# First expert group of each feed-forward stage prepared inside the last attention batch and the last state-space batch

## The chip, the cores and the metric

One core of one Trainium2 chip. The metric is device time in microseconds (us) of one execution. Engines: TensorE (PE, its weight loads as PEld), VectorE (DVE), ScalarE (ACT), GpSimd (POOL), and SyncE (SP), which only issues DMAs here. Every engine runs its own instructions in their written order and waits on counting semaphores (`wait_ge`); whoever produces something counts a semaphore up (`then_inc`).

## The reference

Input `Q` is 8 batches x 1024 tokens x 128 channels, float32. Four residual stages follow one another:

```python
x = x + attention(layernorm(x), rot_w, scale, bias)      # one head, rotated q/k/v, softmax, output normalised per row
x = x + ffn(layernorm(x), gate_w, gate_b, ...)           # 1 shared + 8 routed experts, top 2 by softmax gate
x = x + state_space(layernorm(x), W_in, conv_w, ...)     # 4 heads, convolution, scan over the tokens, gate, W_out
x = x + ffn(layernorm(x), gate_w, gate_b, ...)           # the same expert weights again
```

In `ffn`, the gate is `probs = softmax(x @ gate_w + gate_b)`, of which the two largest are kept as shares `cw`; every expert is `silu(a) * b` of one 128 -> 256 projection, followed by a 128 -> 128 projection, and the routed ones are weighted with their share.

## The kernel before

All 8192 tokens stay in on-chip memory as `X`, 64 tiles of 128 tokens. The four stages run one after the other.

**Attention** takes one batch (8 tiles, t = 0 to 7) at a time. For each tile PE transposes the exponentials of tile t, computes the scores of tile t + 2 and weighs the values of tile t - 1 (`attend` on PE); DVE takes the row maximum (L1304) and copies results out (`o_copy`), ACT takes the exponential (L567) and copies the transposed tile (L576). The last batch is written out apart (`attend(B - 1, True)`), the middle ones are a loop. At the end of each half batch the results are normalised (`norm_1` on DVE, `norm_power` on POOL, `norm_2` on DVE) and added to `X`.

**Experts** (`experts(k)`, k = 0 and 1) takes groups of 4 tiles (512 tokens), 16 groups a stage, 9 experts a group (p = 0 is the shared one). Preparing a group is a chain over the engines: rows are normalised (`rows` on DVE L1394 to L1403, `power` on POOL L391, `rows_3` on DVE L1407, `rows` on ACT L603), transposed on PE (`rows_t`, L948), copied twice by ACT (L610, L614), their rounding remainder formed on POOL (`rows_lo`, L397); PE computes the gate's logits (`gate`, L955), DVE runs 20 small dependent steps on them (`gate`, steps n = 0 to 19, L1419 to L1464, with one tanh by ACT, L618, between), PE transposes the shares (`gate_t`, L963), ACT copies them twice (L625, L626), and SP writes them to DRAM (L304) and reads them back broadcast to all partitions (L308, four DMAs into `cwB`). A step of an expert is then: 6 matmuls (`hidden`), `silu` on ACT (L636), `multiply` on DVE (L1476), `weigh` by the broadcast share on DVE (L1491), `high` on ACT (L645), `low` on POOL (L405), 3 matmuls (`output`). `hidden` runs three experts ahead: `hidden(g0, -3)` is expert 0 of the first group, `-2` expert 1, `-1` expert 2, and the same numbers go for `silu`, `multiply` and `weigh`. The steps of the groups to come (g + 1, g + 2) are woven into each group. Only the first two groups of each stage are prepared in the open, ahead of the group loop: this is the run of calls at the head of `experts(k)` on each engine.

**State space** takes one batch of 8 tiles at a time, t = 0 to 7 (`sequence`), the last one again written out. Each tile is a short chain: DVE builds the decays (`decay_scan`, L1644), the part from the state (`from_state`, L1658), the mixed matrix (`mixed`, L1651), takes convolution taps (`tap`, L1629, L1632), the next state (`next_state`, L1667), adds the finished tile to `X` (`leave`, L1684) and gates (`gated`, L1674); PE projects the tile ahead (`rows_in`, L1090), computes state (L1134) and inner part (`intra`, L1120 and L1124), and turns and projects the finished tile (`turn`, `leave`, L1140 to L1146).

The scratch memory `AF` is laid out three times, once for each kind of stage, and the parts overlap between stages; `cwB`, `sil`, `gw` belong to the experts, `Pr`, `PT`, `Osb`, `vf` to attention, `dB`, `bcv`, `xT2` and others to the state space. PE's results lie in 8 banks of PSUM, `PS[:, 0]` to `PS[:, 7]`. Before, the gate's intermediate values lie partly in PSUM (`lgp`), partly in `lgs`.

## Time and profile before

| | us |
|---|---|
| median of 3 runs | 1604.18 |
| lowest and highest | 1602.01, 1605.13 |
| the profiled execution, whole | 1605.83 |
| its span (what the profile's rows cover) | 1604.0 |

In the span the stages lie as follows: attention to about 348 us, experts 0 to about 737, state space to about 1217, experts 1 to the end. A row of a timeline reads: start, duration, engine, line of the kernel, operation, what it writes and reads, and in brackets how long the engine stood idle before it and what ended that. A row of the windows gives, for a stretch, the busy time and count of each engine, and the clock that TensorE was granted (1.00 is 2.4 GHz, 0.50 is 1.2 GHz).

### The profile page before, as it was taken

The numbers are of one execution on the slowest core, as the hardware profiler recorded it, in microseconds if no ns is written. First come the engines' busy times: TensorE is split into PE (matmuls) and PEld (weight loads), VectorE is DVE, ScalarE is ACT, GpSimd is POOL, SyncE is SP. The second block draws the span as 40 slices with busy tenths as digits, with TensorE's granted clock in tenths as the row PEclk, the third lists the DMA queues.
The fourth block names the chain that finished last, engine by engine and source line by source line (L and its number), as shares of the span: only waits on it lengthen the run. The fifth ranks groups of instructions, "written<-read, shape, count | busy, mean of one in ns | idle before, by whom it ended". The sixth has DMA issues, their size and how long they took to land. (4 is left out here: it accounts for less than half of the span.)

```text
span 1604.0 us, 28542 instructions
## 1 busy us (share of the span) xinstructions
PE 1463.1 (91%) x7834; PEld 1209.6 (75%) x7834; DVE 1128.0 (70%) x3200; ACT 905.3 (56%) x1773; POOL 750.8 (47%) x802
## 2 busy tenths in 40 slices
PE   2999999979999999996899999999997999999998
PEld 1888888877777777774787887887885777777776
DVE  3677676757777777765476777677675777777775
ACT  1555555546666766664454554455434666666675
POOL 1030110015666666662345455455554666666665
PEclk8999999988999999997799999999998999999999
DMA  5000000003312321230111011011101322332232
GB/s 166 5 1 0 0 0 0 0 1 106 106 60 99 106 103 56 105 106 1 54 54 54 1 54 53 1 54 54 54 1 54 113 83 100 115 119 73 105 119 73
DMA packets 42264, 96.44 MB, mean 60 GB/s; under 512 B 4500, under 2 KB 24395, under 8 KB 41163
## 3 DMA queue, kind: packets, MB, share of 16 engines
q1 hardware_dynamic: 38108, 93.21, 16.7%
q10 hardware_dynamic: 4078, 2.33, 0.5%
q8 instruction: 32, 0.52, 0.1%
q14 instruction: 46, 0.37, 0.1%
HBM read 90.68 MB, written 4.85 MB: 60 GB/s over the span
## 5 line engine op out<-in xcount | busy, mean ns | idle before, releaser
L405 POOL TENSOR_TENSOR kl<-AF,kh 128x512 fp32r<-128x512 f32 x288 | 371.2, 1289 | 219.8 <-ACT kh L645 219.8
L1476 DVE SCALAR_TENSOR_TENSOR PS<-PS,b1n,AF 128x512 f32<-128x512 f32 x256 | 194.1, 758 | 111.6 <-ACT AF L636 107.3
L636 ACT ACTIVATE AF<-PS,b1n 128x512 f32<-128x512 f32 x288 | 197.2, 685 | 102.2 <-PE PS L279 102.1
L277 PE MATMUL PS<-AR,w1h 128*128 128x512 f32 x576 | 236.0, 410 | 14.6 <-DVE AF L1491 14.3
L279 PE MATMUL PS<-AR,w1l 128*128 128x512 f32 x576 | 229.5, 398 | 0.0
L278 PE MATMUL PS<-AR,w1h 128*128 128x512 f32 x576 | 228.7, 397 | 0.0
L645 ACT ACTIVATE kh<-AF 128x512 fp32r<-128x512 f32 x288 | 181.3, 630 | 51.8 <-PE PS L279 44.8
L1491 DVE TENSOR_TENSOR AF<-PS,AF 128x512 f32<-128x512 f32 x256 | 176.9, 691 | 13.0 <-DMA AF<-cw_rows 2.4
L277 PEld LDWEIGHTS PS<-AR,w1h 128*128 128x128 f32 x576 | 109.6, 190 | 61.8 <-DVE AF L1491 37.5
L1090 PE MATMUL PS<-wt,AF 128*128 128x256 f32 x512 | 139.5, 421 | 0.0
L279 PEld LDWEIGHTS PS<-AR,w1l 128*128 128x128 f32 x576 | 109.5, 190 | 26.1
L278 PEld LDWEIGHTS PS<-AR,w1h 128*128 128x128 f32 x576 | 109.9, 191 | 22.3
L906 PEld LDWEIGHTS PS<-AF 128*128 128x128 f32 x1024 | 122.8, 192 | 3.9
L277 PE MATMUL PS<-kh,w2h 128*128 128x512 f32 x288 | 121.7, 422 | 3.5 <-POOL kl L405 3.4
L906 PE MATMUL PS<-AF 128*128 128x128 f32 x1024 | 124.4, 275 | 0.0
L567 ACT ACTIVATE AF<-PS,nbias 128x1024 f32<-128x1024 f32 x64 | 71.3, 1115 | 89.7 <-DVE nbias L1308 89.7
L1304 DVE TENSOR_REDUCE nmx<-PS 128x1 f32<-128x1024 f32 x64 | 78.4, 1224 | 56.0 <-PE PS L279 54.9
L1090 PEld LDWEIGHTS PS<-wt,AF 128*128 128x128 f32 x512 | 103.7, 213 | 14.8 <-issue 1.0
L279 PE MATMUL PS<-kh,w2l 128*128 128x512 f32 x288 | 113.7, 395 | 0.0
L278 PE MATMUL PS<-kl,w2h 128*128 128x512 f32 x288 | 113.6, 394 | 0.0
L603 ACT ACTIVATE AF<-X,fnm,frs 128x128 f32 (+1 forms) x128 | 52.7, 482 | 96.4 <-DVE fnm L1407 96.4
L476 POOL TENSOR_TENSOR xD<-y,xD 128x256 f32<-128x256 f32 x56 | 40.7, 727 | 121.1 <-DVE y L1658 121.1
(250 smaller groups left out, 3146.7 us busy)
## 6 DMA issues: line engine op xcount, KB each, us to landing
AF<-cw_rows SPq DMA_DIRECT2D x128, 512.0 KB, 5.4
AF<-decay_rows SPq DMA_DIRECT2D x8, 2048.0 KB, 7.0
X<-in_L_attn_a_Q_dram SPq DMA_DIRECT2D x8, 512.0 KB, 3.7
out_dram<-X SPq DMA_DIRECT2D x16, 256.0 KB, 2.3
AF<-in_L_ffn_rw_dram ACTq DMA_DIRECT2D x1, 1024.0 KB
AF<-in_L_ffn_rw_dram ACTq DMA_DIRECT2D x1, 512.0 KB
cw_rows<-cwT SPq DMA_DIRECT2D x32, 16.0 KB
AF<-in_L_attn_b_W_in_dram ACTq DMA_DIRECT2D x1, 384.0 KB
```

The source lines that it names most:

```text
L277: pe.matmul(dst, ah, bh, start=start, stop=False)
L278: pe.matmul(dst, ah, bl, start=False, stop=False)
L279: return pe.matmul(dst, al, bh, start=False, stop=stop)
L405: pool.tensor_tensor(gl[:, o, :], gw[:, p % 3, :], fp(gh[:, o, :]), ALU.subtract).then_inc(s["f_lo"], 1)
L567: act.activation(Pr[:, t % 2, :], PS[:, 2 * (t % 2):2 * (t % 2) + 2, :], ACT.Exp, bias=nbias[:, t:t + 1], accum_out=lsum[:, t:t + 1]).then ...
L636: act.activation(sil[:, o, :], PS[:, 2 * o, :], ACT.Silu, bias=b1[:, ORD[p], 0:1]).then_inc(s["f_s"], 1)
L645: act.activation(gh[:, o, :], gw[:, p % 3, :], ACT.Copy).then_inc(s["f_hi"], 1)
L906: m = pe.matmul(PS[:, 6 + t % 2, 0:D], PT[:, t % 2, k * P:(k + 1) * P], vf[:, k, :], start=(k == 0), stop=(k == T - 1))
L1090: pe.matmul(PS[:, 2, 0:DI], xT2[:, par, c], wt[:, w, :], start=(w == 0), stop=(w == PAD))
L1304: dve.tensor_reduce(nmx[:, t:t + 1], PS[:, 2 * (t % 2):2 * (t % 2) + 2, :], AX.XY, ALU.max, negate=True).then_inc(s["a_nm"], 1)
L1476: m = dve.scalar_tensor_tensor(gw[:, 0, :] if p == 0 else h, h, b1[:, ORD[p], 1:2], sil[:, o, :], ALU.add, ALU.mult)
L1491: dve.tensor_tensor(gw[:, p % 3, :], PS[:, 2 * o + 1, :], cwB[:, par, e, :], ALU.mult).then_inc(s["f_w"], 1)
```

## The change

The preparation of group 0 of each expert stage moves into the last batch ahead of it; of group 1, only the row statistics and scaling. The helper functions are taken out of `experts` unchanged except for a bank or a buffer given as an argument, and are renamed with `e_`.

- Buffers: `AF` is laid out anew, so that `cwB` overlaps no buffer of attention and only `dB` of the state space (hence the new wait of SP); the scaled rows lie in `xn` and `xTf`, which the last batch no longer needs.
- Last attention batch: DVE takes the statistics of group 0 at t = 0 and of group 1 at t = 3, and 5 gate steps of group 0 at each of t = 4 to 7; ACT scales the rows at t = 1 and t = 4, copies the transposed rows at t = 3 and t = 6 and takes the tanh at t = 4; PE transposes the rows at t = 3, computes the logits at t = 4, and the first `hidden` ahead of the last `weigh`.
- Last state-space batch: the same at t = 0 to 7, the gate's transpose and ACT's copies of the shares included (t = 7), the first `hidden` ahead of the last `turn`.
- Early gate steps use `lgs` alone (on-chip memory in place of PSUM).
- At the head of `experts`, DVE does the last `norm_2` after its first `multiply`, and nine gate steps of group 1 stand between the first `weigh` and the third `multiply`.

The diff, cut to its core:

```diff
-        at[:] = [0, 0]
+        at[:] = [8 * S, 0]
         qh, ql = part(1, [S]), part(1, [S])
...
-        fxn = part(0, [G4, D])
-        fxf = part(0, [GT])
+        fxn = xn[:, 0:G4, :]
+        fxf = xTf[:, 0:GT]
...
             for g in range(NG):
+                if g < 2:
+                    sp_.wait_ge(s["m_L"], (B - 1 + g) * T)
                 shares_to_all(1, g, g % 2)
...
             def attend(b, last):
                 if not last:
                     rows_power(b + 1, "a")
+                else:
+                    e_power(0)
+                    e_power(1)
                 norm_power(b, 0)
+                if last:
+                    e_rows_lo(0, 0)
                 norm_power(b, 1)
...
+                if k == 0:
+                    e_shares_lo(g0 + 0)
+                e_low(g0 + 0, -1, 0)
+                e_rows_lo(g0 + 1, 1)
...
+                    if last and t == 0:
+                        e_power(NG)
+                    if last and t == 2:
+                        e_rows_lo(NG, 0)
+                    if last and t == 4:
+                        e_power(NG + 1)
+                    if last and t == T - 1:
+                        e_shares_lo(NG)
...
                     act.activation(PT[:, t % 2, :], PS[:, 4:6, :].rearrange("p a n -> p (a n)"),
                                    ACT.Copy).then_inc(s["a_ptc"], 1)
+                    if last and t == 1:
+                        e_rows(0, 0)
+                    if last and t == 3:
+                        e_rows_t(0, 5)
+                    if last and t == 4:
+                        e_rows(0, 1)
+                        e_gate(0)
+                    if last and t == 6:
+                        e_rows_high_first(0)
...
+                if k == 0:
+                    e_gate_t(g0 + 0, 3)
+                e_silu(g0 + 0, -3, 0)
+                e_rows_t(g0 + 1)
+                e_silu(g0 + 0, -2, 0)
+                e_rows_high(g0 + 1, 1)
+                e_high(g0 + 0, -1, 0)
+                e_gate(g0 + 1)
+                e_silu(g0 + 0, -1, 0)
...
                         channels(*follow(b, t, par)[:2])
+                    if last and t == 1:
+                        e_rows(1, NG)
+                    if last and t == 2:
+                        e_rows_t(NG, 1)
+                        e_rows_high_first(NG)
+                    if last and t == 4:
+                        e_gate(NG)
+                    if last and t == 5:
+                        e_rows(1, NG + 1)
+                    if last and t == T - 1:
+                        e_gate_t(NG, 0)
...
                     for k in range(T):
+                        if last and t == 4 and k == 4:
+                            pe.wait_ge(s["f_xf"], 1)
                         m = pe.transpose(PS[:, 4 + k // 4, (k % 4) * P:(k % 4 + 1) * P],
...
+                    if last and t == 4:
+                        pe.wait_ge(s["a_oc"], b * T + 2)
+                        e_gate(0, PS[:, 7, P:])
+                    if last and t == 6:
+                        pe.wait_ge(s["f_lg"], 1)
                     if t >= 1:
                         weigh(b, t - 1)
+                    if last and t == 3:
+                        pe.wait_ge(s["a_ptc"], b * T + t + 1)
+                        e_rows_t(0, 5)
                 if not last:
                     queries(b + 1)
+                else:
+                    pe.wait_ge(s["su_w"], 6)
+                    e_hidden(0, -3, 0)
                 weigh(b, T - 1)
...
                 if k == 0:
-                    pe.wait_ge(s["su_w"], 6)
-                    pe.wait_ge(s["a_x"], 2 * B)
+                    e_gate_t(g0 + 0, 0, 3)
+                    pe.wait_ge(s["a_oc"], B * T)
                 else:
                     pe.wait_ge(s["m_x"], NT)
...
+                e_rows_t(g0 + 1)
+                pe.wait_ge(s["f_ctc"], 2 * g0 + 2)
+                e_hidden(g0 + 0, -2, 0)
+                pe.wait_ge(s["su_fin"], k + 2)
+                e_gate(g0 + 1)
+                e_hidden(g0 + 0, -1, 0)
...
+                    if last and t == 2:
+                        e_rows_t(NG, 1)
+                    if last and t == 3:
+                        pe.wait_ge(s["f_xh"], NG + 1)
+                        e_gate(NG, PS[:, 1])
+                    if last and t == T - 1:
+                        e_gate_t(NG, 0, 0)
                     if t < T - 1:
                         state(b, t)
                     intra(b, t)
...
                 if last:
+                    pe.wait_ge(s["f_ctc"], 2 * NG + 2)
+                    e_hidden(NG, -3, 0)
                     turn(b * T + T - 1, T - 1)
...
+                lg = all_lg if early is None else {n: lgs[:, n] for n in range(12)}
+                logits = PS[:, 7, 0:G4 * NE] if early is None else early
+                ranks = rank_p if early is None else rank[:]
...
+                    if last and t == 0:
+                        e_rows(0, 0)
+                        e_rows_2(0)
+                    if last and t == 1:
+                        e_rows_3(0)
+                    if last and t == 3:
+                        e_rows(0, 1)
+                        e_rows_2(1)
+                    if last and t == 4:
+                        e_rows_3(1)
...
+                    if last and t >= 4:
+                        first_gate(5 * (t - 4))
...
-                gate(g0 + 0, 0, 0, GN + 1)
-                multiply(g0 + 0, -3, 0)
-                gate(g0 + 1, 1, 0, CUT)
-                multiply(g0 + 0, -2, 0)
-                weigh(g0 + 0, -2, 0, 0)
-                multiply(g0 + 0, -1, 0)
-                weigh(g0 + 0, -1, 0, 0)
...
+                e_multiply(g0 + 0, -3, 0)
+                if k == 0:
+                    norm_2(B - 1, 1)
+                    dve.wait_ge(s["a_x"], 2 * B)
+                else:
+                    dve.wait_ge(s["m_x"], NT)
+                e_multiply(g0 + 0, -2, 0)
+                e_gate(k, g0 + 1, 1, 0, 3)
+                e_weigh(k, g0 + 0, -2, 0, 0)
+                e_gate(k, g0 + 1, 1, 3, CUT)
+                e_multiply(g0 + 0, -1, 0)
+                e_weigh(k, g0 + 0, -1, 0, 0)
...
+                    if last and t == 0:
+                        e_rows(1, NG)
+                        e_rows_2(NG)
+                    if last and t == 1:
+                        e_rows_3(NG)
+                    if last and t == 4:
+                        e_rows(1, NG + 1)
+                        e_rows_2(NG + 1)
+                    if last and t == 5:
+                        e_rows_3(NG + 1)
+                    if last and t in (3, 4, 5, 6):
+                        e_gate(1, NG, 0, 5 * (t - 3), min(5 * (t - 2), GN + 1), PS[:, 1, 0:G4 * NE])
```

## Rows read from the trace of the kernel before

**Rows 1.** Page: busy time and share of each engine, then two costliest groups.
```profile
PE 1463.1 (91%) x7834; PEld 1209.6 (75%) x7834; DVE 1128.0 (70%) x3200; ACT 905.3 (56%) x1773; POOL 750.8 (47%) x802
...
L1476 DVE SCALAR_TENSOR_TENSOR PS<-PS,b1n,AF 128x512 f32<-128x512 f32 x256 | 194.1, 758 | 111.6 <-ACT AF L636 107.3
L636 ACT ACTIVATE AF<-PS,b1n 128x512 f32<-128x512 f32 x288 | 197.2, 685 | 102.2 <-PE PS L279 102.1
```

**Rows 2.** Windows: stretch, length, busy time (count) of each engine, clock, DMA.
```profile
325.00:345.00 20.00, 20.00 (x158) 19.02 (x157) 11.90 (x39) 10.72 (x16) 1.01 (x1) 1.00 0.00 1
...
347.95:355.30 7.35, 0.10 (x1) 0.00 (x0) 4.73 (x28) 0.60 (x2) 2.01 (x2) 0.64 0.00 0
355.30:373.70 18.40, 15.24 (x46) 11.57 (x47) 8.93 (x43) 9.46 (x19) 5.78 (x5) 0.50 0.19 55
...
1231.30:1241.00 9.70, 7.31 (x38) 5.88 (x37) 6.78 (x21) 5.11 (x9) 3.86 (x3) 1.00 0.60 220
```

**Rows 3.** Timeline, end of attention and head of experts 0.
```profile
344.31 3.74 PE L906 MATMUL PS<-AF 128*128 128x128 f32 x32
...
364.03 1.28 ACT L636 ACT_TABLE_LOAD   x1
...
367.13 0.59 ACT L625 ACTIVATE cwT<-PS 73x512 f32<-73x512 f32 x1 [1.07 <-PE PS L963]
...
373.50 0.69 DVE L1491 TENSOR_TENSOR AF<-PS,AF 128x512 f32<-128x512 f32 x1 [0.62 <-DMA AF<-cw_rows]
...
375.55 0.69 DVE L1491 TENSOR_TENSOR AF<-PS,AF 128x512 f32<-128x512 f32 x1
```

**Rows 4.** Timeline, end of the state space and head of experts 1.
```profile
1216.43 0.35 DVE L1684 SCALAR_TENSOR_TENSOR X<-PS,yrs,X 128x128 f32<-128x128 f32 x1 [1.06 <-PE PS L1146]
...
1237.68 0.69 DVE L1491 TENSOR_TENSOR AF<-PS,AF 128x512 f32<-128x512 f32 x1 [1.74 <-DMA AF<-cw_rows]
...
1239.13 0.69 DVE L1491 TENSOR_TENSOR AF<-PS,AF 128x512 f32<-128x512 f32 x1
```

**Rows 5.** Timeline: durations of preparing and of six hidden matmuls.
```profile
350.71 1.14 DVE L1340 SCALAR_TENSOR_TENSOR X<-AF,nrm,X 128x128 f32<-128x128 f32 x4
...
360.48 0.19 DVE L1419 TENSOR_TENSOR PS<-PS,bc 128x32 f32<-128x32 f32 x1
...
363.22 0.19 DVE L1447 TENSOR_TENSOR lgs<-lgs,PS 128x32 f32<-128x32 f32 x1
...
1216.82 0.87 DVE L1394 BATCH_NORM_STATS2 fst<-X 128x6 f32<-128x128 f32 x4
...
1218.24 0.17 DVE L1403 TENSOR_SCALAR fve<-fmv 128x4 f32<-128x4 f32 x1
...
1219.74 1.65 ACT L603 ACTIVATE AF<-X,fnm,frs 128x128 f32<-128x128 f32 x4 [4.18 <-DVE fnm L1407]
...
1231.50 0.96 PE L955 MATMUL PS<-gws,AF 128*128 128x8 f32 x8
...
1232.31 0.48 PE L277 MATMUL PS<-AR,w1h 128*128 128x512 f32 x1
...
1233.78 0.40 PE L277 MATMUL PS<-AR,w1h 128*128 128x512 f32 x1
```

**Rows 6.** Timeline: waits in the last state-space batch.
```profile
1180.88 0.70 PE L1109 MATMUL PS<-AF 128*128 128x256 f32 x2 [0.41 <-DVE AF L1667]
...
1193.63 0.49 PE L1101 MATMUL PS<-AF 128*128 128x128 f32 x2 [1.21 <-ACT AF L748]
...
1203.30 0.42 DVE L1667 TENSOR_TENSOR AF<-PS,hc 128x256 f32<-128x256 f32 x1 [1.38 <-PE PS L1134]
...
1212.65 0.70 PE L1120 MATMUL PS<-xD,mk 128*128 128x256 f32 x2 [0.55 <-POOL xD L476]
```

**Rows 7.** Timeline: a small DVE instruction beside one of POOL.
```profile
1191.00 0.68 DVE L1632 SCALAR_TENSOR_TENSOR AF<-tail,cw,AF 128x2 f32<-128x2 f32 x1
1191.05 0.61 POOL L462 TENSOR_TENSOR AF<-AF,dtv 128x256 f32<-128x256 f32 x1
```

More of the change, by code:

```diff
@@ L834, in _, with e_rows_t, e_gate @@
         def _(pe):
+            def e_rows_t(g, bank=6):
+                reached(pe, s["f_xh"], g)
+                for t in range(G4):
+                    pe.wait_ge(s["f_xn"], g * G4 + t + 1)
+                    m = pe.transpose(PS[:, bank, t * P:(t + 1) * P], fxn[:, t, :], ident)
+                m.then_inc(s["f_tr"], 1)
+            def e_gate(g, logits=PS[:, 7]):
+                pe.wait_ge(s["f_xf"], g + 1)
+                reached(pe, s["f_cw"], g)
+                for t in range(G4):
+                    m = pe.matmul(logits[:, t * NE:(t + 1) * NE], fxf[:, t * P:(t + 1) * P], gws[:],
+                                  start=True, stop=True)
+                m.then_inc(s["f_gl"], 1)
@@ new lines, in e_output @@
+            def e_output(g, p, par):
+                e, o = ORD[p], (par * NX + p) % 2
+                if p == 0:
+                    reached(pe, s["f_yc"], g)
+                    pe.wait_ge(s["f_c3"], g + 1)
+                    pe.matmul(PS[:, 4, :], b2r[:], cw3[:], start=True, stop=False)
+                pe.wait_ge(s["f_lo"], g * NX + p + 1)
+                mm3(pe, PS[:, 4, :], w2h[:, e, :], w2l[:, e, :], gh[:, o, :], gl[:, o, :],
+                    start=False, stop=(p == NX - 1)).then_inc(s["f_o"], 1)
```

642 lines of the change are left out of this document (296 added, 346 removed).

## The prediction, made before the changed kernel ran

> **What bounds the kernel now.** I began with the busy shares and the two costliest groups of the page: PE is busy 91% of the span, DVE 70% [rows 1], so over most of the time whatever takes PE's time sets the end. The windows then show where this does not hold. Inside attention PE is busy all the 20.00 us of a stretch of 20.00 us [rows 2]. Right behind the last attention batch it is busy 0.10 of 7.35 us, and for the next 18.40 us it works at a granted clock of 0.50, its lower level of 1.2 GHz [rows 2]. This is the open preparation of group 0 of experts 0. Nothing else runs then, so here the chain over the engines sets the time.
>
> The timeline measures both gaps from one fixed point to another. As the end point I take the third weighing step on DVE, `weigh(g0, -1)`, since from there on DVE's instructions are the same before and after, and group 0 runs at its usual pace. At the first boundary the last attention matmul run starts at 344.31 and ends at 348.05, and that step starts at 375.55 [rows 3]: 27.5 us. At the second, the last `leave` of the state space starts at 1216.43 and that step at 1239.13 [rows 4]: 22.7 us. The change can gain only in these 50 us. The rest of the expert stages keeps its instructions and their order.
>
> **What the moved work costs in the last attention batch.** PE is full there, so its added work counts one for one. Four row transposes take 0.5 us (no row at full clock shows them alone; eight logit matmuls take 0.96 [rows 5], so half). Logits take 0.96 us. Six hidden matmuls start at 1232.31 and the next lot at 1233.78 [rows 5]: 1.47 us. At t = 4 PE stands in front of its fifth transpose until ACT has copied the transposed rows; queued behind it are the scores, the weighing, and with them DVE's next maximum. That copy is as wide as the one of L625, 0.59 us [rows 3]; four transposes cover part of it. Bounds 0 and 0.6, taken 0.3. In all 3.2 us.
>
> DVE's and ACT's added work lies beside PE's: in those 20 us DVE is busy 11.90 and ACT 10.72 [rows 2]. DVE gets twice the statistics, 1216.82 to 1218.41, 1.6 us [rows 5], and 20 gate steps; twelve steps lie between 360.48 and 363.22 [rows 5], 0.23 us each, so 4.6. ACT gets twice 1.65 us [rows 5] and some copies. All this spreads over some 36 us, with over 8 us of room on either engine in each 20. ACT's tanh waits for DVE's third gate step, and DVE's gate waits for the weighing that PE does behind the logits; queued behind the tanh is the next exponential. I find this about 1 us ahead of PE's need. If that cover is gone, it costs PE an exponential or a copy, bounded by 0 and 2 us; taken 0. POOL is nearly idle (1.01 of 20 us), so the powers and the remainder that it gets are free.
>
> **The chain behind attention.** It starts when the last weighing ends, 348.05 + 3.2 = 351.25. Then follow: shares transposed 0.5, two ACT copies 1.1 (0.59 and a second one pipelined behind it), the table load 1.28 [rows 3], silu 0.69, multiply 0.76 [rows 1], the last `norm_2` on DVE 1.3 (its four updates are 1.14 [rows 5]), multiply 0.76, three gate steps 0.69, weigh 0.69 [rows 3], nine gate steps 2.05, multiply 0.76. That is 10.6, with four handovers between engines of about 0.1 each 11.0. So `weigh(g0, -1)` starts at about 362.3 where it started at 375.55: **13.2 us gained**. What hides the broadcast: from the end of the copy L625 (367.72) to the first weighing, released by the DMA at 373.50, 5.8 us pass [rows 3]; in the new order that copy ends at about 352.5, so the shares are there at 358.3 and the first weighing is due at 358.8. If the DMA is later, it costs one for one.
>
> **What the moved work costs in the last state-space batch.** Here the steps alternate between DVE and PE as the bound, so I go by tile.
> - t = 0: 1.6 us of statistics on DVE. In the next tile PE waits for DVE's next state (the row at 1180.88) [rows 6], so it passes through: 1.4 to 1.6, taken 1.5.
> - t = 1 and 2: ACT's 1.65 us of scaling [rows 5] stands before the square and the copy that PE's `leave` needs, 0.3 beyond its cover; row transposes 0.5. Together 0.8.
> - t = 2 and 3: POOL's remainder waits for ACT's two copies, and the next `carried` and `joined` are queued behind it; PE gets the logits, 0.96. In that tile PE waits 1.21 us for the convolution, which waits for DVE's taps (the row at 1193.63) [rows 6], so most of it is hidden: taken 0.1.
> - t = 4: statistics and five gate steps, 2.7 us on DVE, of which the 1.38 us hide that DVE idles in such a tile (the row at 1203.30) [rows 6]: 1.3.
> - t = 5: five steps and `rows_3`, 1.4, hidden by the same idle time; ACT's scaling 0.3.
> - t = 6: 1.15 us of gate steps ahead of a tile in which PE waits for POOL, and POOL for DVE (the row at 1212.65) [rows 6]: all of it, 1.15.
> - t = 7: the first hidden matmuls, 1.47, stand before `turn`, which had to wait for DVE's gating anyway for about 0.5: 0.9.
>
> The sum is 6.0 us. Its bounds: if PE's work alone counted, 3.4 less what falls into its waits, 2.5; if all of DVE's 8.1 (two statistics, 20 steps, two short ones) and the hidden matmuls counted, 9.6.
>
> One cost has no place in this list. Early gate steps read on-chip memory where they read PSUM before. A DVE instruction on three elements per partition took 0.68 us while POOL's L462 ran 0.61, and both ended together [rows 7]. The Trainium skill (GPSIMD Engine Reference, 8. Key points) says that POOL shares its memory interfaces with DVE and that DVE instructions with two inputs from on-chip memory contend; the row agrees. By that rule ten of the 20 steps could each wait for a POOL instruction, up to 0.6 us a step. I take nothing for it: behind `gated`, where the steps stand, POOL is mostly done with the next tile; the bounds above cover 3 us of it.
>
> **The chain behind the state space.** The last `leave` starts at 1216.43 + 6.0 = 1222.4. Then: leave 0.35 [rows 4], row transposes 0.5, the second hidden 1.47, silu 0.69, multiply 0.76, three steps 0.69, weigh 0.69, nine steps 2.05, multiply 0.76, handovers 0.3: 8.3. `weigh(g0, -1)` starts at 1230.7 where it started at 1239.13: **8.4 us gained**. Here the broadcast is issued some 9 us ahead of its use, so the 1.74 us that DVE waited for it [rows 4] go too. SP's new waits for `m_L` are over a tile or a batch before the shares exist. The other addresses in the scratch memory have no price in any row; taken as nothing, from -1 to +1.
>
> **Sum.** 13.2 + 8.4 = 21.6 us. The span becomes 1604.0 - 21.6 = 1582.4, the profiled execution 1584.2 by the same 1.83 around it; the median of the runs lies 1.65 below the profiled execution, so 1604.18 - 21.6 = **1582.6**.
>
> **The rivals.**
> - *The state-space batch pays double*: each hand-over in the wrong order (ACT's scaling before the square, POOL's remainder before `carried`) stalls its queue, and the 6 us become 12. For it: every engine there is in use, POOL and ACT in the chain [rows 6]. Against: idle time stands in most tiles. 1588.6. Chance 0.16.
> - *The clock falls in the first boundary as it did*: PE is idle there in pieces between 352 and 363. In the slow stretch 46 matmuls took 15.24 us, 0.33 each; in the fast one 38 took 7.31, 0.19 [rows 2]. Some 30 matmuls at the low rate cost 4 us: 1586.7. For it: the fall after 7.35 nearly idle us. Against: in 1231.30 to 1241.00 PE was busy 7.31 of 9.70 us, with a gap, and kept 1.00 [rows 2]; by my chain it is busy about 7.8 of 11.8 us. Chance 0.08. The Trainium skill (TensorE: Matmul & The Clock Gate, Part 4: PE-mode transpose) adds that transposes do not count as activity in the same way, which would make it likelier; no run here shows that.
> - *Slower*: the low clock, once caught at the new boundary, lasts on into the groups. The price is 0.14 us a matmul; from (21.6 + 3.2) / 0.14 = 177 matmuls, 20 expert steps, the change loses. At 200 matmuls a boundary: 1582.6 + 56 = 1638. Against: before, the clock rose as soon as the matmuls followed one another. Chance 0.04, slower by other ways 0.01.
> - *It does not do what it says*: the lead of group 0 is given back in groups 0 to 2, because group 2 and the broadcasts follow a clock of their own: 1604. Against: their waits are on counts of the same chain, and no DMA but the broadcast enters. Chance 0.05.
>
> **How the numbers follow.** My forecast has 0.66. The two bounds of the state-space batch (2.5 and 9.6) and of the attention stalls (0 to 2) put the gain between 16 and 25, and the runs spread by 1.5 about their median: 1577 to 1590, which takes in the first two rivals. Measuring can tell 0.2%, 3.2 us, from no change. Faster: 0.66 + 0.16 + 0.08 = 0.90; same 0.05; slower 0.05.
>
> **What would show it.** Right: PE's last attention run ends near 351; the third L1491 of experts 0 starts some 14 us after the last attention matmul run; clock 1.00 over both boundaries; the last `leave` of the state space starts about 6 us later, counted from the start of its batch. Wrong: a table load that delays the exponentials, brackets of more than 1 us before the transposes L918 in the last batch, waits for DMA at the first weighings, or a lead that shrinks between group 0 and group 3.

## The result, and the profile after

The kernel after takes 1581.33 us (median of 4 runs, 1580.75 to 1582.67), the kernel before in the same comparison 1603.92 (4 runs, 1602.01 to 1605.13). The ratio is 0.9861, with a 95% interval of 0.9844 to 0.9879: 22.6 us faster. Forecast were 21.6 us less, 1582.6. The profiled execution took 1580.75 us, its span is 1578.9.

The page of after, against [rows 1]: busy shares, the granted clock in 40 slices (tenths), and the group of the weighing (L1365), of which busy time, mean ns and idle time before it are given; then the same group (L1491) on the page of before.

```profile
PE 1453.8 (92%) x7834; PEld 1201.4 (76%) x7834; DVE 1126.9 (71%) x3200; ACT 904.5 (57%) x1773; POOL 753.4 (48%) x802
...
PEclk9999999999999999996899999999999999999999
...
L1365 DVE TENSOR_TENSOR AF<-PS,AF 128x512 f32<-128x512 f32 x256 | 176.8, 691 | 10.6
```

```profile
L1491 DVE TENSOR_TENSOR AF<-PS,AF 128x512 f32<-128x512 f32 x256 | 176.9, 691 | 13.0 <-DMA AF<-cw_rows 2.4
```

Nothing in these totals would tell where 22 us went: nearly the same instructions run in a shorter span. Only the clock's mean (0.974 against 0.959) and the weighing, which has lost the DMA among its releasers (2.4 us before), point to the boundaries. The windows there (sums of busy time of PE, PEld, DVE, ACT and POOL, then the granted clock, the DMA share and GB/s), against [rows 2]: the last attention batch, the first boundary from the end of attention to the second weighing of group 0, and the second boundary from the last `leave` to the same weighing.

```profile
325.00:345.00 20.00, 19.75 (x160) 18.74 (x158) 13.53 (x52) 12.93 (x21) 3.29 (x3) 1.00 0.01 2
348.57:358.80 10.23, 8.51 (x41) 5.97 (x39) 7.40 (x30) 7.14 (x12) 6.08 (x5) 1.00 0.56 207
1205.26:1214.00 8.74, 7.51 (x38) 5.94 (x38) 6.09 (x21) 4.47 (x9) 3.79 (x3) 1.00 0.40 157
```

Inside attention PE is as full as it was, DVE and ACT have taken in the moved work (DVE 11.90 to 13.53, ACT 10.72 to 12.93). Behind it PE is now busy 8.51 of 10.23 us at a granted clock of 1.00, where it had been busy 0.10 of 7.35 and then at 0.50.

The timeline of the first boundary, against [rows 3]:

```profile
331.29 0.66 PE L1025 MATMUL PS<-mk,AF 128*128 128x128 f32 x4 [0.25 <-ACT xTf L536]
...
346.62 1.95 PE L1011 MATMUL PS<-AF 128*128 128x128 f32 x16
...
348.40 0.60 PE L888 MATMUL PS<-mk,cwt 128*73 128x128 f32 x4
...
349.04 0.59 ACT L556 ACTIVATE cwT<-PS 73x512 f32<-73x512 f32 x1 [4.38 <-PE PS L888]
...
350.13 1.28 ACT L567 ACT_TABLE_LOAD   x1
...
352.15 0.75 DVE L1350 SCALAR_TENSOR_TENSOR AF<-PS,b1n,AF 128x512 f32<-128x512 f32 x1 [2.14 <-ACT AF L567]
...
353.00 1.14 DVE L1548 SCALAR_TENSOR_TENSOR X<-AF,nrm,X 128x128 f32<-128x128 f32 x4
...
354.18 0.76 DVE L1350 SCALAR_TENSOR_TENSOR PS<-PS,b1n,AF 128x512 f32<-128x512 f32 x1
...
355.40 0.68 DVE L1365 TENSOR_TENSOR AF<-PS,AF 128x512 f32<-128x512 f32 x1
...
357.93 0.75 DVE L1350 SCALAR_TENSOR_TENSOR PS<-PS,b1n,AF 128x512 f32<-128x512 f32 x1
...
358.79 0.69 DVE L1365 TENSOR_TENSOR AF<-PS,AF 128x512 f32<-128x512 f32 x1
...
360.87 0.69 DVE L1365 TENSOR_TENSOR AF<-PS,AF 128x512 f32<-128x512 f32 x1
...
374.12 0.69 DVE L1365 TENSOR_TENSOR AF<-PS,AF 128x512 f32<-128x512 f32 x1
```

`row_max` of tile 2 of the last batch and the eighth weighing in the kernel before, and that `row_max` in the kernel after:

```profile
319.63 1.23 DVE L1304 TENSOR_REDUCE nmx<-PS 128x1 f32<-128x1024 f32 x1 [1.36 <-PE PS L279]
...
390.86 0.69 DVE L1491 TENSOR_TENSOR AF<-PS,AF 128x512 f32<-128x512 f32 x1
```

```profile
316.92 1.23 DVE L1512 TENSOR_REDUCE nmx<-PS 128x1 f32<-128x1024 f32 x1 [1.36 <-PE PS L279]
```

The last attention matmul ends at 346.62 + 1.95 = 348.57, and `weigh(g0, -1)` starts at 358.79. (I call the weighings by their rows, so `weigh(g0, -2)` is the first and `weigh(g0, -1)` the second; the prediction calls the latter the third, for expert 0 has none.) Before, the points were 348.05 and 375.55. The two executions don't share a clock: `row_max` of tile 2 of the last batch, ahead of anything that was changed, starts at 319.63 before and at 316.92 after, so 2.71 us of the difference arose earlier and are not the change's. (The run before_fill below is the kernel before up to the end of attention, and there the same instruction starts at 316.71: two executions of the same instructions differ that much.) On the time axis of before attention ends at 351.28, 3.23 later than it did, and the weighing starts at 361.50: **14.05 us gained**. At the eighth weighing of the stage the two kernels are still 16.74 us apart (390.86 and 374.12): 14.03 and those 2.71. The lead is kept.

The last state-space batch: `gated` of tiles 0 and 1, the last `leave`, and the two weighings behind it, against [rows 4]; then `gated` of tile 0 in the kernel before.

```profile
1157.84 0.42 DVE L1746 TENSOR_TENSOR yb<-PS,AF 128x256 f32<-128x256 f32 x1 [0.58 <-PE PS L1169]
...
1165.37 0.42 DVE L1746 TENSOR_TENSOR yb<-PS,AF 128x256 f32<-128x256 f32 x1
...
1205.26 0.35 DVE L1756 SCALAR_TENSOR_TENSOR X<-PS,yrs,X 128x128 f32<-128x128 f32 x1 [1.77 <-PE PS L1191]
...
1209.77 0.69 DVE L1365 TENSOR_TENSOR AF<-PS,AF 128x512 f32<-128x512 f32 x1
...
1213.15 0.69 DVE L1365 TENSOR_TENSOR AF<-PS,AF 128x512 f32<-128x512 f32 x1
```

```profile
1174.77 0.42 DVE L1674 TENSOR_TENSOR yb<-PS,AF 128x256 f32<-128x256 f32 x1 [0.58 <-PE PS L1124]
```

From `gated` of tile 0 to the last `leave` there are 47.42 us; before, 1174.77 to 1216.43, 41.66. The batch costs 5.76 more. From that `leave` to `weigh(g0, -1)` there are 7.89 us instead of 22.70. That is 14.81 less, and **9.05 us gained** with the batch. Here too the lead is kept: the eighth weighing follows `weigh(g0, -1)` after 15.33 us, before after 15.44. Between the boundaries, from the eighth weighing of experts 0 to the last batch's first `gated`, 783.72 us pass, before 783.91. Both boundaries together gain 23.1, by the medians 22.6.

### The profile page after: what moved, and what is told of

It reads as the page before. It is cut to its first block and busy times, and to the rows that moved or that the text cites. A ratio compares the mean times of both kernels' runs of the same rounds, so it can differ in the third digit from the quotient of the medians.

```text
span 1578.9 us, 28545 instructions
## 1 busy us (share of the span) xinstructions
PE 1453.8 (92%) x7834; PEld 1201.4 (76%) x7834; DVE 1126.9 (71%) x3200; ACT 904.5 (57%) x1773; POOL 753.4 (48%) x802
## 5 line engine op out<-in xcount | busy, mean ns | idle before, releaser
L1365 DVE TENSOR_TENSOR AF<-PS,AF 128x512 f32<-128x512 f32 x256 | 176.8, 691 | 10.6
L529 ACT ACTIVATE xn<-X,fnm,frs 128x128 f32 (+1 forms) x128 | 52.7, 482 | 81.4 <-DVE fnm L1276 81.4
```

The costliest lines, as they stand in the source:

```text
L1365: dve.tensor_tensor(gw[:, p % 3, :], PS[:, 2 * o + 1, :], cwB[:, par, e, :], ALU.mult).then_inc(s["f_w"], 1)
```

## The experiments

All are compared with the kernel before, run on the same chip in the same lot. Each time is a median, with the ratio to before and its 95% interval. The medians of before were 1603.92 beside the kernel after and 1603.37, 1603.02 and 1603.75 in the three lots of experiments, so the lots lie within 0.9 us of each other.

### One side at a time

The first kernel is the one after with the open preparation of experts 1 put back, the second the one after with that of experts 0 put back:

```diff
-                    if last and t == 0:            # state space: and all other early calls
+                    if EARLY[1] and last and t == 0:
...
-                    if last and t == 0:            # attention: and all other early calls
+                    if EARLY[0] and last and t == 0:
...
+                else:                              # experts(k): the calls of the kernel before, in their order
+                    e_rows_t(g0 + 0)
+                    e_gate(g0 + 0)
...
```

> The kernel after, with the preparation of the second expert stage back in the open behind the state space, as in the kernel before; only the attention side is moved. By the reading of the two traces (the third weighing of experts 0 came 14.05 us earlier, start-up taken out) it should run 14 us below the kernel before, 1590 us, and its state-space batches and second boundary (22.7 us from the last `leave` to the third weighing) should be as before. Rival 1, part of the gain comes from the other addresses in the scratch memory or from group 0 to 2 giving the lead back: 1595 or more, or a stage that is longer than before. Rival 2, the two sides help each other: less than 11 us here and less than 6 in the other run, with 22.6 together.

> The kernel after, with the preparation of the first expert stage back in the open behind attention; only the state-space side is moved. By the traces the last state-space batch became 5.76 us longer and the chain behind it 14.81 us shorter, a gain of 9.05: 1595 us, and with the other run the sum is 23. If the layout or a lead that shrinks takes part in it, the sum of the two differs from 22.6 by over 2 us.

Measured: attention side alone 1589.57 us (0.9908, 0.9883 to 0.9933), 13.8 below before (1603.37 there). State-space side alone 1592.43 (0.9930, 0.9913 to 0.9946), 10.9 below. Their sum is 24.7, 2.1 above the 22.6 of both, just beyond the 2 us that were to show an interaction. That does not show one: the intervals are wide (10.7 to 18.8 us and 8.7 to 13.9), and the gains read from the traces, 14.05 and 9.05, lie inside them. With the state-space side alone the first boundary takes 27.40 us from the last copy of attention to the second weighing (346.72 to 374.12; before 348.09 to 375.55, 27.46), the second one 7.89 (1220.85 to 1228.74), as in the kernel after; and attention ends 1.37 us earlier than in the profiled execution of before, a difference that `row_max` of tile 2 already has (318.25, 1.38 earlier). So the state-space side gives 9 by the rows; what the medians show beyond it is not told from the spread of the runs. With the attention side alone the first boundary is nearly as after (10.32 us from the last copy to the second weighing, 348.15 to 358.47; 10.19 there), the last state-space batch as before (41.65 us), and the second boundary takes 24.1 (1198.35 to 1222.47), 1.4 longer than before: there the granted clock is 0.59 in 1213.00 to 1222.47, where it was 1.00 behind 1231.30 in the kernel before [rows 2]. Neither the new layout, which both runs have, nor a shrinking lead shows in these rows.

### Was it the low clock?

```diff
+                    fill(30)      # at the head of experts(0); 16 at the head of experts(1)
                     pe.wait_ge(s["a_x"], 2 * B)
                 rows_t(g0 + 0)
+                fill(2)
                 gate(g0 + 0)
+                fill(7)
                 rows_t(g0 + 1)
                 hidden(g0 + 0, -3, 0)
+                fill(3)
                 gate_t(g0 + 0, 0)
```

`fill` computes into a bank that is free then, and nothing reads it.

> The kernel before, with matmuls that nobody reads put into TensorE's idle stretches at the two boundaries (30 and 16 at the start, 12 between the steps) so that its granted clock should stay at its upper level there; nothing is moved. It asks how much of the 22.6 us was the low clock and how much the open chain. Theory, the chain over the engines: of the PE steps that stood at the lower clock only the transposes and the logits of group 0 and the transposed shares lie on the chain, 0.9 + 0.9 + 0.5 us at the first boundary and 0.9 + 0.9 at the second, so about 4 us gain, 1600 us. Rival, the low clock was a main part: every slow matmul counts (46 by 0.14 us at the first, some 30 at the second), about 10 us, 1594. If the clock stays low in spite of the added matmuls: no change.

Measured: 1602.21 us, 0.9994 (0.9975 to 1.0013), no change that can be told. The windows of this run, first boundary from the end of attention, then group 0, then group 0 of experts 1:

```profile
344.95:352.03 7.08, 7.08 (x33) 5.54 (x31) 4.31 (x26) 0.18 (x1) 2.01 (x2) 1.00 0.00 0
352.03:370.40 18.37, 12.93 (x61) 9.06 (x61) 9.58 (x45) 10.57 (x21) 6.09 (x5) 1.00 0.16 62
370.40:378.00 7.60, 7.39 (x25) 5.92 (x26) 6.62 (x25) 3.27 (x5) 4.05 (x4) 0.78 0.33 131
1230.60:1244.00 13.40, 12.64 (x45) 9.89 (x45) 9.19 (x28) 6.91 (x14) 5.67 (x5) 0.75 0.23 87
```

The clock does stay at 1.00 through the whole preparation, where it had been 0.64 and 0.50. Yet the second weighing comes only 1.36 us sooner (345.23 to 371.33, 26.10, instead of 27.46), since the first one waits longer for its broadcast, 2.08 us instead of 0.62:

```profile
369.87 0.69 DVE L1500 TENSOR_TENSOR AF<-PS,AF 128x512 f32<-128x512 f32 x1 [2.08 <-DMA AF<-cw_rows]
```

And PE, which then stands idle for 2.73 us in front of it, is granted 0.78 of its clock in group 0, where in the kernel before it had 1.00 by then:

```profile
375.00:382.00 7.00, 6.53 (x28) 4.99 (x27) 6.62 (x25) 2.81 (x5) 4.55 (x4) 1.00 0.22 91
```

Counted to the eighth weighing, 0.64 us are gained at the first boundary (42.13 for 42.77) and 2.23 lost at the second (40.37 for 38.14), where the clock is 0.75 behind the preparation and the broadcast took longer (6.51 us from the end of the copy to the first weighing, 5.39 before); the copy of the shares itself came only 0.30 us sooner. Both expectations were too high: over the two open preparations the upper clock gave 0.77 us to the first weighing of the one and 0.30 to the copy of the other, so the low clock was not what the 50 us consisted of. They were the chain, and the change gained by making it shorter. What the kernel before would take if its clock also stayed up behind the preparation is not shown, for the added matmuls only moved the fall there.

### The table load

```diff
                 if k == 0:
+                    act.activation(tbl[:], b1[:, 0, 0:1], ACT.Silu)
                     e_gate_t(g0 + 0, 3)
```

> The kernel after, with one silu on one column put on ScalarE behind the last copy of the attention batch, whose result nobody reads, so that the table load of 1.28 us is done while ScalarE waits for the transposed shares. If the table load is on the chain behind attention as the prediction's sum has it, the third weighing of experts 0 starts about 1.2 us earlier, at the same place for everything else, and the time falls to 1580. Rival: behind it the last `norm_2` or the nine gate steps end at the same time anyway, and the time stays at 1581.3 with the weighing in its place.

Measured: 1582.09 us, 0.9863 (0.9846 to 0.9881). In the trace, the copy of the shares, the silu, the small multiply ahead of `norm_2`, and the first weighing:

```profile
350.48 0.59 ACT L557 ACTIVATE cwT<-PS 73x512 f32<-73x512 f32 x1 [2.86 <-PE PS L890]
...
351.45 0.68 ACT L568 ACTIVATE AF<-PS,b1n 128x512 f32<-128x512 f32 x1
...
352.84 0.86 DVE L1546 TENSOR_TENSOR nrm<-nrm 128x4 f32<-128x4 f32 x1
...
356.83 0.69 DVE L1367 TENSOR_TENSOR AF<-PS,AF 128x512 f32<-128x512 f32 x1 [0.61 <-DMA AF<-cw_rows]
```

The silu now starts 0.97 us behind the start of the copy, not 2.39; the load is off the path. The weighing starts 6.35 us behind it, and did so in the kernel after (349.04 to 355.40, 6.36). A bracket appears that after doesn't have: DMA. From the end of the copy, 351.07, to this start are 5.76 us, the value that the prediction had read from [rows 3]. So the kernel after has two branches behind attention that, if the 5.76 us hold there too, end within 0.05 us of each other, and shortening the one gives nothing. The branch that was shortened did not get 1.28 us shorter either, only the 0.61 that it now waits: the small multiply took 0.86 us instead of 0.15 and ended at 353.70, where POOL's L364 (from 352.41, 1.27 us) ended at 353.68. What this is comes out in the next run.

### Both branches shorter, and a surprise

```diff
-                    e_gate(0, 0, 0, n, min(n + 5, GN + 1), PS[:, 7, P:P + G4 * NE])
+                    e_gate(0, 0, 0, n, min(n + 7, GN + 1), PS[:, 7, P:P + G4 * NE])
...
                     e_hidden(0, -3, 0)
+                    e_gate_t(0, 0, 3)      # was at the head of experts(0), behind the last weigh
                 weigh(b, T - 1)
```

The early table load is in this kernel as well, here behind `e_gate_t` on ACT.

> In the run with the early table load the first weighing started 6.35 us after the first copy of the shares started, as in the kernel after, but now with 0.61 us of waiting for the broadcast. Theory: at the first boundary two branches end together, silu to `norm_2` to multiply, and copy to broadcast (5.8 us from the end of the copy to its use), so that to shorten one gives nothing. This kernel takes both away: the early gate steps go 7 to a tile instead of 5 (ready one tile earlier), the shares are transposed ahead of the last weighing instead of behind it, and the table is loaded before the silu is due. The first weighing should then wait for no DMA and start at least 1.4 us earlier, counted from the end of the last attention matmul run (6.83 us in the kernel after), and the time falls by 1.4 to 1.8 us, to 1579.7. Rival: something else (`norm_2`, TensorE's second hidden) ends there too, and the first weighing stays within 0.5 us of its place; time 1581.3.

Measured: 1585.50 us, 0.9896 (0.9880 to 0.9913): slower than the kernel after, against both expectations, by 4.2 us of the medians (two kernels of its own lot, below, take 1580.40 and 1580.62). No wait for the DMA is left, as the theory had it; but:

```profile
352.03 1.26 POOL L364 TENSOR_TENSOR cw<-cwT,cw 9x512 fp32r<-9x512 f32 x1
...
352.09 1.22 DVE L1546 TENSOR_TENSOR nrm<-nrm 128x4 f32<-128x4 f32 x1 [0.26 <-POOL nrm L398]
...
353.35 3.22 DVE L1550 SCALAR_TENSOR_TENSOR X<-AF,nrm,X 128x128 f32<-128x128 f32 x4
...
353.86 1.29 POOL L358 TENSOR_TENSOR kl<-AF,kh 128x512 fp32r<-128x512 f32 x1 [0.57 <-ACT kh L577]
...
355.11 1.31 POOL L350 TENSOR_TENSOR AR<-xTf,AR 128x512 fp32r<-128x512 f32 x1
```

The four updates of `norm_2` (L1550) take 3.22 us instead of 1.14, the small multiply ahead of them (L1546) 1.22 instead of 0.15. Each long row ends with one of POOL's: 353.31 and 353.29, 356.57 and 356.42. In the kernel after the same four ran from 353.00 to 354.14, in a gap of POOL between its instructions at 350.97 to 352.24 and at 354.27. The earlier preparation had moved `norm_2` out of that gap. PE then idled 3.52 us and had 0.81 of its clock in 350.5 to 362.

The test of this: one POOL instruction moved, everything else as in that run.

```diff
                 if last:
                     e_rows_lo(0, 0)
+                    e_shares_lo(0)         # was behind the power, at the head of experts(0)
                 norm_power(b, 1)
```

> The run with the early shares was 4 us slower than the kernel after: there `norm_2` on VectorE took 3.22 us for its four updates (1.14 in the kernel after) and the small multiply before it 1.22 (0.15), beside three POOL instructions of 1.26 to 1.31 us that ended when they did. This kernel is that one with a single POOL instruction moved: the remainder of the shares goes ahead of the power that `norm_2` waits for, so that POOL is idle when `norm_2` runs. Theory, the two engines keep each other off where VectorE reads two operands from on-chip memory: `norm_2` takes 1.2 to 1.3 us again, the first weighing starts 2 to 4 us earlier than in that run, and the time falls by 4 to 5, to 1580.5. Rival, the long rows come from the broadcast's DMA, which writes the same memory then: they stay long, 1585.

Measured: 1581.24 us, 0.9868 (0.9850 to 0.9886), 4.3 below the run without it by the medians.

```profile
348.27 1.25 POOL L364 TENSOR_TENSOR cw<-cwT,cw 9x512 fp32r<-9x512 f32 x1 [4.75 <-ACT cw L557]
...
349.30 1.77 SPq L309 DMA_DIRECT2D AF<-cw_rows  x4
...
351.50 0.16 DVE L1545 TENSOR_TENSOR nrm<-nrm 128x4 f32<-128x4 f32 x1 [0.37 <-POOL nrm L398]
351.70 1.14 DVE L1549 SCALAR_TENSOR_TENSOR X<-AF,nrm,X 128x128 f32<-128x128 f32 x4
...
353.11 1.29 POOL L358 TENSOR_TENSOR kl<-AF,kh 128x512 fp32r<-128x512 f32 x1 [1.64 <-ACT kh L576]
```

`norm_2` is back at 1.14, while the broadcast (L309) is under way as before (the DMA engines are busy 0.92 of those 1.14 us); so POOL did it and not the DMA. Counted from the transposes of attention's tile 7, the eighth weighing of the stage comes after 31.56 us in the kernel after, 33.69 in the run with the early shares, and 30.69 in this one: so the contention had cost 3.0 us here, and shortening both branches is worth 0.87, too little for the time to tell. Of the 4.2 us by which the run with the early shares lost to the kernel after, 2.1 lie in this boundary; another 1.6 come between the eighth weighing and the first `gated` of the state space (374.12 to 759.40, and 376.54 to 763.45), where the clock is 0.96 and 0.97, and were not traced to the edit.

### The nine gate steps

```diff
-                e_gate(k, g0 + 1, 1, 3, CUT)
                 e_multiply(g0 + 0, -1, 0)
                 e_weigh(k, g0 + 0, -1, 0, 0)
+                e_gate(k, g0 + 1, 1, 3, CUT)
```

> The kernel after, with the nine gate steps of group 1 that stand between the first and the second weighing (2.05 us in the prediction's sum) put behind the second one. Theory, they are on the chain at both boundaries: the silu in front of the multiply ends at 356.32 and 1210.73, so `weigh(g0, -1)` starts 1.5 us earlier at each and the time falls by 3.0, to 1578.3. Rival, group 0 is itself bound by VectorE, which then does the same steps there: the weighing comes 1.5 us earlier, but the lead is gone by group 1 or 2 and the time stays at 1581.3.

Measured: 1580.40 us, 0.9864 (0.9843 to 0.9884), as the kernel after. The first three weighings:

```profile
356.02 0.68 DVE L1365 TENSOR_TENSOR AF<-PS,AF 128x512 f32<-128x512 f32 x1
...
357.84 0.69 DVE L1365 TENSOR_TENSOR AF<-PS,AF 128x512 f32<-128x512 f32 x1
...
361.99 0.69 DVE L1365 TENSOR_TENSOR AF<-PS,AF 128x512 f32<-128x512 f32 x1
```

`weigh(g0, -1)` follows the first weighing after 1.82 us instead of 3.39, 1.57 sooner, as expected. The one behind it follows after 5.97 instead of 5.47: the lead is gone with the next weighing, and 0.5 us more. The rival holds: from the first weighing to the third, DVE is busy 5.02 of 5.47 us in the kernel after and 5.21 of 5.97 here, so it is the limit there, and its instructions cost the same on either side of the mark.

### The tiles of the state space

```diff
-                    if last and t == 0:
+                    if isinstance(b, int) and b == B - 2 and t == 4:      # ahead of next_state
                         e_rows(1, NG)
                         e_rows_2(NG)
```

with `rows_3`, POOL's power and ACT's scaling (tile 6) moved into the same batch.

> The kernel after, with the statistics of the second stage's first group put into the last state-space batch but one (tile 4, where VectorE waits 6.59 us for TensorE), its scaling on ScalarE into tile 6 of that batch, in place of tiles 0 and 1 of the last one. Theory: the costs read for these tiles, 1.30 and 0.66 us, are theirs and vanish, since the new places have idle time: 1579.4, tiles 0 to 2 of the last batch 6.2, 6.1 and 6.2 us as in the kernel before. Rival: the costs only move (the tile with the scaling, or POOL's power in the other batch, gets longer by as much): 1581.3.

Measured: 1577.74 us, 0.9836 (0.9818 to 0.9854), 3.6 below the kernel after by the medians, though the intervals overlap. I name an interval by the `gated` that ends it. Interval 1 falls from 7.53 to 6.23 us, the whole 1.30; interval 2 only from 6.77 to 6.55, since PE's row transposes stay there. The new place is free: DVE has the statistics done and waits another 3.45 us.

```profile
1126.85 0.86 DVE L1263 BATCH_NORM_STATS2 fst<-X 128x6 f32<-128x128 f32 x4
...
1131.88 0.42 DVE L1739 TENSOR_TENSOR AF<-PS,hc 128x256 f32<-128x256 f32 x1 [3.45 <-PE PS L1179]
```

So the rows of intervals 1 and 2 account for 1.5 us of gain. In the profiled execution the batch as a whole shows none: from the first `gated` to the last `leave` it takes 47.51 us (47.42 in the kernel after), since interval 7 takes 6.38 instead of 5.35 and the way from there to the last `leave` 3.51 instead of 2.92, at a lower clock (0.81 in 1193.00 to 1201.00; last section). The rest of the 3.6 is not shown to be the edit's: the tile in which the statistics now stand took 9.11 us here and 10.76 in the kernel after, but it took 9.11, too, in the run with the nine steps moved, which lacks this edit, and in the kernel before 10.76 in one batch, 9.10 in the next and 10.77 in the third.

```diff
+                if early is not None and k == 1:
+                    lg = {n: lgs[:, n] if n in (1, 2, 8, 9) else lgp1[:, n] for n in range(12)}   # PSUM, bank 1
```

> The kernel after, with the intermediate values of the early gate steps in the last state-space batch kept in PSUM, where the kernel before keeps them, instead of the other on-chip memory; every instruction and its place stays. The prediction took nothing for VectorE and POOL being in each other's way there. Theory: the longer rows (two of the 20 steps at 0.45 to 0.47 instead of 0.19, a POOL instruction beside the scan at 1.47 instead of 0.61) are such a cost, but only the steps' part goes, 0.5 us: 1580.8, not to be told from no change; the steps should all be 0.18 to 0.20. Rival: the long rows stay as they are (they have another cause). Third: they cost the 3 us of the bound, 1578.

Measured: 1580.62 us, 0.9862 (0.9837 to 0.9887), not to be told from the kernel after. The third gate step beside POOL's `carried`, in the kernel after and in this one:

```profile
1179.01 0.61 POOL L486 TENSOR_TENSOR hc<-AF,dec 128x256 f32<-128x256 f32 x1
...
1179.21 0.45 DVE L1297 TENSOR_TENSOR lgs<-lgs,g 128x32 f32<-128x32 f32 x1
```

```profile
1179.37 0.60 POOL L487 TENSOR_TENSOR hc<-AF,dec 128x256 f32<-128x256 f32 x1
...
1179.59 0.19 DVE L1300 TENSOR_TENSOR lgs<-PS,g 128x32 f32<-128x32 f32 x1
```

With an operand in PSUM the step takes 0.19 again, at the same place beside the same instruction. Interval 6 falls from 5.88 to 5.62 us, no other changes by more than 0.03. For the gate steps, the cost of POOL that the prediction left out was 0.26 us in the state space.

### Put together

On top of the early statistics, tile 4's statistics go to tile 2 (DVE still waited 2.71 us there), the row transposes from tile 2 to tile 1 (PE waited 0.99 us), and the values of the gate steps into PSUM:

```diff
-                    if last and t == 4:
+                    if last and t == 2:      # ahead of next_state
                         e_rows(1, NG + 1)
                         e_rows_2(NG + 1)
...
+                    if last and t == 1:      # between state and intra; was at t == 2, ahead of state
                         e_rows_t(NG, 1)
```

> The run with the early statistics, with the other places of the last state-space batch that the tile costs point to: the statistics of the second group move from tile 4 to tile 2, where VectorE still waits 2.71 us for TensorE; the row transposes of the first group from tile 2 to tile 1, where TensorE waits 0.99 us for POOL; the gate steps keep their values in PSUM. Theory, costs follow idle time: tile 4 falls from 6.79 to about 5.9, tile 2 from 6.55 to 6.2, tile 6 by 0.26; the time by 1.5, to 1576.2. Rival, what is taken from one tile comes back in the next, since the engines follow one another by less than a tile: 1577.7.

> Both of the other two kernels of this lot together. The two boundaries are 850 us apart, so their gains should add: if the early shares with POOL moved give 0.9 us against the kernel after, 1575.3. Rival: as the run with only the state-space edits, 1576.2, or slower where the first boundary gains nothing.

Measured: 1576.52 us (0.9833, 0.9816 to 0.9851) and, with the early shares, 1574.60 (0.9828, 0.9813 to 0.9844), the lowest of all, 6.7 below the kernel after by the medians; the two intervals of 0.9813 to 0.9844 and 0.9844 to 0.9879 touch. The 1.9 us between these two kernels can't be told from no difference. (Of the numbers expected, 6.79, which stands there under tile 4, is interval 5, and tiles 2 and 6 are intervals 2 and 6.) The costs followed the idle time: intervals 1 to 7 take 6.23, 6.11, 6.29, 5.88, 5.34, 5.60 and 5.37 us. In the kernel after they took 7.53, 6.77, 6.29, 5.89, 6.79, 5.88 and 5.35, in the kernel before 6.23, 6.11, 6.22, 5.89, 5.35, 5.35 and 4.30. Of the 5.05 us that the moved work cost up to `gated` 7, 3.7 are gone, and none of them came back later: from the first `gated` to the last `leave` there are 43.74 us instead of 47.42.

## Why the prediction was right

**What bounds, and where the change can gain.** Right. The gain lies in the two boundaries (14.05 + 9.05), and the rest kept its pace: the lead of each boundary was the same, within 0.2 us, at the eighth weighing.

**PE in the last attention batch, +3.2.** Measured 3.23. The stall at tile 4 was taken at 0.3 from a copy's length: the bracket of L1025 is 0.25. DVE's and ACT's work lay beside PE's, as the windows say, and cost it nothing.

**The chain behind attention, 11.0.** Measured 10.22. From the rows above, term by term: shares transposed 0.47, two copies 1.09, table load and silu 2.02, multiply 0.85, `norm_2` 1.18, multiply and three steps 1.22, weighing and nine steps 2.53, multiply 0.86. The order was as forecast. The sum was 0.8 too long because neighbouring rows overlap: the multiply of 0.76 and three steps stood in the sum with 1.45 and took 1.22, the weighing and nine steps with 2.74 and took 2.53, and four handovers of 0.1 were added on top. Durations of neighbouring rows of one engine, added up, came out too long. (The sign that the step starts "some 14 us after the last attention matmul run" does not follow from this sum, which has 11.0 from the end of that run.)

**The broadcast, just in time.** The prediction had it 0.5 us ahead of its use (358.3 and 358.8). It was 0.01 ahead, if the 5.76 us of the run with the early table load hold here (349.63 + 5.76 = 355.39, used at 355.40): the chain came out shorter than forecast and used the margin up. So the sum was right as a time, but not as a list of what each term would give back if it were taken away: the 1.28 us of the table load gave nothing, since 0.61 us became a wait for the broadcast and the rest went to POOL.

**The last state-space batch, +6.0.** Measured 5.76. By tile, forecast and measured: statistics at t = 0, 1.5 and 1.30; scaling and transposes, 0.8 and 0.66; logits, 0.1 and 0.07; statistics and steps at t = 4, 1.3 and 1.44; t = 5, 0.3 and 0.53; t = 6, 1.15 and 1.05; t = 7, 0.9 and 0.71. The idle time that [rows 6] show ahead of each step did decide what was hidden, and the runs with the statistics moved confirm it from the other side.

**The chain behind the state space, 8.3.** Measured 7.89, for the reason above. Neither weighing waits for a DMA.

**The nine steps, 2.05 in both chains.** The one term that the runs show to be mis-read as part of the gain's path. It stands on the way to the mark `weigh(g0, -1)`, and is there; but the mark is not the end. Behind it DVE is the limit (busy 5.02 of 5.47 us up to the third weighing), and to move the steps past it moved nothing but the mark. The forecast was not harmed, since both kernels were compared at the same mark with the same work behind it.

**The cost taken as nothing, DVE and POOL.** For the gate steps in the state space right within 0.26 us. (The row that the prediction read for it, L1632, works on two elements per partition, not three; nothing hangs on that.) But it was looked for there alone. In the run with the early shares `norm_2`, which reads both operands in on-chip memory, took 3.22 us instead of 1.14 beside POOL, while weighing, with one operand in PSUM, keeps its 0.69 there. The Trainium skill (GPSIMD Engine Reference, 8. Key points) has it that POOL's memory interfaces are shared with DVE, and that DVE instructions with two inputs from on-chip memory contend with it; the trace agrees. In the first boundary it cost 3.0 us in that run, and in the kernel after `norm_2` escaped it by 0.76 us on one side and 0.13 on the other. The prediction's 1.3 us for `norm_2` was right by that gap, which it did not know of: that was luck. In the last attention batch one row of the kernel after does show the cost: L1525 took 1.00 us instead of 0.29 and ended at 344.09, where POOL's L349 had ended at 343.95. PE was the limit there, and it cost nothing.

**The rivals.** The state-space batch did not pay double (5.76, not 12). The clock stayed at 1.00 over both boundaries; in the run with the early shares it fell there (0.81) with 3.52 us of idle PE, so this rival was near. The lead was not given back. Slower by a lasting low clock did not occur in any run. Against it the prediction held that the clock had risen "as soon as the matmuls followed one another"; the rows of before do not say so: at the first boundary the matmuls follow one another from 368.46, at 0.63 us each, and only the one at 373.72 is shorter (0.49, then 0.39).

## What to carry to other kernels

Sum a chain from fixed point to fixed point in one timeline, and before taking a step off it, look which other branch ends at the same place: here two did within 0.05 us, and one edit alone was worth nothing. When work is moved on DVE, look what POOL does at the new place, for instructions that read two operands from on-chip memory; moving one POOL instruction was worth 3.0 us by the rows. Put moved work where a bracket shows its engine waiting: the same statistics cost 1.30 us in one tile and nothing that the rows show in another.

## What the runs showed of the hardware

Beside POOL's wide instructions (128x512, 128x256 and 9x512 here), a DVE instruction with both operands in on-chip memory (not PSUM) doesn't get slower in proportion, but stands until POOL's instruction ends: 0.15 became 1.22 and 0.86, 0.19 became 0.45. Not every POOL instruction does this: beside POOL's power on 128x4 (L397 in the kernel after, 341.50, 1.01 us) a gate step with two such operands kept its 0.19 us (L1313, 341.99). It also works the other way: POOL's L486 of 0.61 us took 1.47 beside DVE's scan (1187.30, in interval 5).

In one tile of each of the first seven state-space batches (interval 4) PE runs at half its clock for a while, in the kernel after and in the one before, and the tile's length changes from batch to batch. One such stretch of the kernel after:

```profile
1126.90:1132.00 5.10, 5.10 (x15) 4.20 (x16) 0.02 (x1) 2.89 (x6) 0.67 (x2) 0.51 0.00 0
```

DVE is busy 0.02 of these 5.10 us: it waits 6.59 us for PE there, and this tile takes 9.1 us (at a mean granted clock of 0.81) or 10.8 (at 0.68) where its neighbours take 5 to 7. Ahead of it PE had waited 1.81 us for ACT. That wait alone does not decide it: in the run with the attention side alone PE waited 1.80 us at the same place of the seventh batch, the clock was 1.00 over the whole tile (1126.21 to 1133.63), and the tile took 7.42 us. If 7.42 could be had in all seven batches, the kernel after would be 18 us shorter, an estimate from its seven tiles; it was not tried, and no run here shows what keeps the clock up. The same happened once behind tile 6 in the run with the early statistics (L1169 took 1.80 us for 8 matmuls, in other runs 1.00). A difference of 1.65 us between two profiled executions can be this alone, 3.34 where one of them has the 7.42. Whether the spread of the runs comes from it was not tried.
